# Layers 2 and 3 of a four-layer convolution stack: three strips computed after layer 2, strip copies inside the statistics chain, bulk transfers at other places and in two queues

### What does this kernel compute?

```python
# x: (8, 64, 128, 128) float32
def _gn(v, G=32, eps=1e-5):                      # group normalisation: 32 groups of 2 channels
    g = v.reshape(B_, G, C_ // G, H_, W_)
    m = jnp.mean(g, axis=(2, 3, 4), keepdims=True)
    s = jnp.var(g, axis=(2, 3, 4), keepdims=True)
    return ((g - m) / jnp.sqrt(s + eps)).reshape(v.shape)

x = x + _L0_conv_ref(_gn(x), ...)                # layers 0 and 1: before the part that is changed
x = x + _L1_conv_ref(_gn(x), ...)                # (the inverse transform of layer 1 runs inside the changed part)
x = x + _L2_conv_ref(_gn(x), alpha, beta, kernels)   # one 3x3 stencil for all channels
x = x + _L3_conv_ref(_gn(x), K)                      # one 9x9 stencil for all channels
```

### What does the change do?

`MID` goes from 15 to 12: strips 12 to 14 move from ahead of layer 2 to behind it. On TensorE strip 8 also moves ahead of `sums(2)`, and all strips up to 18 follow `sums(3)` except 12 and 13. VectorE copies out strips 6 and 7 (layer 2) and strip 12 (layer 3) inside the chain of statistics, ahead of its wait for the sums. SyncE keeps the strip DMAs, the store of group 0, two of the four loads and the spectrum; these bulk transfers now stand together after strip 11. ScalarE issues the other bulk transfers: the store of group 1 and the load that follows group 0 after it has normalised the 16 tiles, the other load and the stores of groups 2 and 3 in the next round, at tiles 0, 3 and 6 of the inverse transform. ScalarE also writes the last group of `G3` ahead of the square root of layer 2's statistics. In the ninth round SyncE stores groups 1 to 3 after the last strip.

```diff
+    if meanwhile:
+        meanwhile()
     dve.wait_ge(sums_done, turn + 1)
...
-    MID = 15
+    MID = 12
...
+        def load(eng, b, g):
+            for c in range(0, GC, 8):
+                k = GC * ORDER[g] + c
+                eng.dma_start(channels(b, g, c, 8), x1[b, :, k:k + 8, :]).then_inc(x_in[b % 3][g // 2], 16)
+
+        def replace(eng, b, g):
+
+            there = GROUPS * b + g + SLOTS
+            if there < GROUPS * B:
+                eng.wait_ge(stored[b % 2][g], 32 * (b // 2) + 32)
+                load(eng, *divmod(there, GROUPS))
+
+        def store(eng, b, g):
+            eng.wait_ge(out_done, GROUPS * b + (g + 1))
+            for c in range(0, GC, 8):
+                k = GC * ORDER[g] + c
+                eng.dma_start(out[b, :, k:k + 8, :], channels(b, g, c, 8)).then_inc(stored[b % 2][g], 16)
...
-                if 1 <= b < B - 1:
-                    sp.wait_ge(icols_done, NI * b)
-                    load_spectrum(sp, S[1 - s], t.o_sum, b + 1, s_in[1 - s])
                 if before:
                     for u in range(UNITS):
                         if u + NW < UNITS:
                             to_strip(b - 1, u + NW)
                         from_strip(b - 1, u)
-                        if u == 5 and b > 1:
-                            replace(b - 2, 2)
-                            store(b - 2, 3)
-                        if u == 11:
+                        if u == MID - 1:
+                            if b < B - 1:
+                                sp.wait_ge(icols_done, NI * b)
+                                load_spectrum(sp, S[1 - s], t.o_sum, b + 1, s_in[1 - s])
                             if b > 1:
-                                replace(b - 2, 3)
-                            store(b - 1, 0)
-                        if u == MID:
-                            replace(b - 1, 0)
-                            store(b - 1, 1)
-                        if u == 18:
-                            replace(b - 1, 1)
-                            store(b - 1, 2)
+                                replace(sp, b - 2, 2)
+                                replace(sp, b - 2, 3)
+                            store(sp, b - 1, 0)
                 if b == B:
-                    store(b - 1, 3)
+                    for g in range(1, GROUPS):
+                        store(sp, b - 1, g)
...
                         by_phase(b - 1, 1 - s, 1 + q // 4, range(2 * (q % 4), 2 * (q % 4) + 2))
+                    if b > 1:
+                        if q == 0:
+                            replace(act, b - 2, 1)
+                        if q == 3:
+                            store(act, b - 2, 2)
+                        if q == 6:
+                            store(act, b - 2, 3)
...
-                if here:
-                    std(2, b)
                 if before:
                     by_phase(b - 1, 1 - s, 3, ALL)
                 if here:
+                    std(2, b)
                     act.wait_ge(scale_done[2], b + 1)
                     for q in range(NT):
                         normalised(b, s, q)
+                    if before:
+                        store(act, b - 1, 1)
+                        replace(act, b - 1, 0)
                     std(3, b)
...
                 if before:
-                    convolve3(b - 1, range(FIRST, FIRST + 2))
+                    convolve3(b - 1, range(FIRST, FIRST + 3))
                 if here:
                     sums(2, b)
                 if before:
-                    convolve3(b - 1, range(FIRST + 2, MID))
+                    convolve3(b - 1, range(FIRST + 3, MID))
...
-            def scales(n, b, s):
+            def scales(n, b, s, units):
...
-                group_scale_steps(dve, step, ST[n], sums_done[n], pS, std_done[n], ST[n].std, b)
+                group_scale_steps(dve, step, ST[n], sums_done[n], pS, std_done[n], ST[n].std, b,
+                                  (lambda: taken(b - 1, units)) if b > 0 else None)
...
-                    scales(2, b, s)
+                    scales(2, b, s, range(FIRST, FIRST + 2))
                 if before:
-                    taken(b - 1, range(FIRST, MID))
+                    taken(b - 1, range(FIRST + 2 if here else FIRST, MID))
...
-                    scales(3, b, s)
+                    scales(3, b, s, range(MID, MID + 1))
                 if before:
-                    taken(b - 1, range(MID, UNITS))
+                    taken(b - 1, range(MID + 1 if here else MID, UNITS))
```

More of the change, by code:

```diff
@@ L645, with group_scale_steps @@
 CHAIN_SUMS, CHAIN_VAR = 3, 7
-def group_scale_steps(dve, step, s, sums_done, sums, std_done, std, turn):
+def group_scale_steps(dve, step, s, sums_done, sums, std_done, std, turn, meanwhile=None):
     ALU = mybir.AluOpType
@@ L1564, in _ @@
                 sp.dma_start(dst, src).then_inc(const_in, 16)
[L1566 to L1582, removed]
             def to_strip(b, u):
@@ L1601, in _ @@
             for g in range(GROUPS):
-                load(0, g)
+                load(sp, 0, g)
             load_spectrum(sp, S[1], t.o_sum, 1, s_in[1])
@@ L1606, in _ @@
             for n in range(GROUPS, SLOTS):
-                load(*divmod(n, GROUPS))
+                load(sp, *divmod(n, GROUPS))
             def body(b, s, here, before):
```

### What does the profiler show before the change?

How to read it: one execution, slowest core, us unless ns; L and a number is a source line. 1 busy time by engine, 2 the same in 40 slices (tenths; PEclk the granted TensorE clock), 3 DMA queues, 4 the chain that set the end, 5 groups by cost and what they waited for, 6 DMA issues and landing times. The chain is left out here.

```text
span 3851.2 us, 75188 instructions
## 1 busy us (share of the span) xinstructions
PE 3239.8 (84%) x23384; PEld 2438.4 (63%) x23384; DVE 2851.7 (74%) x4717; ACT 1421.6 (37%) x2349; POOL 2364.7 (61%) x1289
## 2 busy tenths in 40 slices
PE   0089999999999999999998665877648889888896
PEld 0068888888888888888886565666535555445552
DVE  4579999999999999999997653777445645555561
ACT  0043333333333333333331220777024344434442
POOL 0069898988898888988987000545033545545553
PEclk9999999999999999999999777899768999999998
DMA  9733333333333333333333687735834565765647
GB/s 219 154 74 94 90 98 88 98 91 98 90 96 92 95 92 95 93 93 97 90 97 73 252 202 153 203 107 138 138 125 102 128 150 131 181 154 140 163 101 189
DMA packets 600138, 478.13 MB, mean 124 GB/s; under 512 B 104656, under 2 KB 516112, under 8 KB 595088
## 3 DMA queue, kind: packets, MB, share of 16 engines
q1 hardware_dynamic: 596864, 472.57, 49.8%
q10 hardware_dynamic: 3088, 2.90, 0.4%
HBM read 258.28 MB, written 71.30 MB: 86 GB/s over the span
## 5 line engine op out<-in xcount | busy, mean ns | idle before, releaser
L415 POOL TENSOR_TENSOR c_pr<-c_pr 128x1024 f32<-128x1024 f32 x384 | 963.6, 2509 | 30.9 <-DVE c_pr L586 11.4
L586 DVE SCALAR_TENSOR_TENSOR c_pr<-c_p,b3p,c_x0o 128x512 f32<-128x512 f32 x640 | 474.9, 744 | 76.7 <-PE c_p L544 67.9
L1789 PE MATMUL s_pc<-s_gw,s_b 128*128 128x512 f32 x960 | 462.1, 633 | 68.7 <-DMA s_gw<-s_g 59.6
L595 DVE SCALAR_TENSOR_TENSOR c_py<-c_x0o,c_w,c_py 128x512 f32<-128x512 f32 x640 | 475.5, 743 | 24.1 <-ACT c_py L461 23.8
L544 PE MATMUL c_p<-c_yh,w_hi 128*128 128x512 f32 x1152 | 457.0, 397 | 7.9 <-DVE c_pr L586 6.7
L544 PE MATMUL c_p<-c_yl,w_hi 128*128 128x512 f32 x1152 | 455.6, 395 | 0.0
L544 PE MATMUL c_p<-c_yh,w_lo 128*128 128x512 f32 x1152 | 454.5, 395 | 0.0
L1289 POOL TENSOR_TENSOR r_out<-r_x,r_out 128x1024 f32<-128x1024 f32 x64 | 154.1, 2407 | 449.6 <-DVE r_out L1358 449.6
L441 POOL TENSOR_TENSOR c_xl<-c_x,c_xh 128x650 fp32r<-128x650 f32 x128 | 218.2, 1704 | 268.6 <-ACT c_xh L494 268.6
L1789 PEld LDWEIGHTS s_pc<-s_gw,s_b 128*128 128x128 f32 x960 | 187.2, 202 | 305.0 <-issue 238.5
L470 ACT ACTIVATE c_th<-c_to 128x650 fp32r (+1 forms) x128 | 95.9, 749 | 651.0 <-PE c_pf L513 569.2
(11 more groups left out here) (221 smaller groups left out, 6998.2 us busy)
## 6 DMA issues: line engine op xcount, KB each, us to landing
s_gw<-s_g SPq DMA_DIRECT2D x160, 272.0 KB, 5.5
c_x<-in_x_rows_dram SPq DMA_DIRECT2D x256, 160.0 KB, 3.2
c_x0o<-c_x0e SPq DMA_DIRECT2D x256, 130.0 KB, 2.4
st_x<-in_x_dram SPq DMA_DIRECT2D x64, 512.0 KB, 15.6
c_to<-c_te SPq DMA_DIRECT2D x256, 128.0 KB, 2.5
c_xr<-in_x_dram SPq DMA_DIRECT2D x256, 128.0 KB, 2.8
x<-c_out SPq DMA_DIRECT2D x256, 128.0 KB, 2.5
a_x<-x SPq DMA_DIRECT2D x64, 512.0 KB, 7.5
```

What stands on the lines that cost most here:

```text
L415: pool.tensor_tensor(PR[:, 2 * k:2 * k + 2, :], PR[:, 2 * k - 2:2 * k, :], PR[:, 2 * k:2 * k + 2, :], ALU.add).then_inc(add_done, 1)
L586: dve.scalar_tensor_tensor(rows(PR[:, k, :] if k < 8 else PL[:, m.s, :]), rows(p3[k % 3][:, :]), t.b3p[:, bass.ds(m.b, 1), k], shifted(m, ...
L595: dve.scalar_tensor_tensor(y, shifted(d, k), w1[:, k:k + 1], y, ALU.mult, ALU.add)\
L1789: ins = pe.matmul(pC[u % 3][:, :], B3[:, kind, quad, :], GW[:, strip_of(u)[1], :, quad:quad + QUADS], start=(quad == 0), stop=(quad == 2))
```

### What were the times without the change?

| | |
|---|---|
| time, median of 3 | 3849.71 us (3844.58 to 3856.06) |
| the profiled execution's own time | 3853.17 us |
| its span | 3851.2 us |
| granted TensorE clock, mean over the span | 0.942 |
| busy share of TensorE, VectorE, ScalarE, GpSimd | 84%, 74%, 37%, 61% |
| layer 3 matmuls (L1789) | 462.1 us busy, 68.7 us idle ahead of them, 59.6 of it for the strips' DMA |
| strip DMA into `GW` | 160 of 272 KB, 5.5 us to landing (median) |
| DMA traffic, mean | 124 GB/s |

### What was predicted before the run?

TensorE was taken to bound the rounds, its waits being what can be won. Terms 42 + 12 + 20 - 6 = 68 us, plus a few from the copies, were called 75 us: 3775 us, range 3740 to 3822.

### Did it help?

The edit saved 2.8% of the run time.

The changed kernel takes 3742.97 us (median of 4 runs, 3739.37 to 3745.8), the kernel before in the same comparison 3852.89 us (4 runs): 109.9 us less, ratio 0.9716 with a 95% interval of 0.9695 to 0.9738. The profiled execution took 3741.1 us, its span is 3738.9 us, and the mean granted clock of TensorE rose from 0.942 to 0.956.

What follows compares the result with a forecast made beforehand.

Steps and rivals of the forecast that it cites:

- How they held the strip: Near a round's end: SyncE stands until a store has landed (8.76 us), only then come last strip's way back and next strips.
- The strip wait: TensorE's wait for the first strip of a round: 58.9 us in 7 waits becomes about 17, a gain of 42.
- The wait for the sums: TensorE's wait of some 2.9 us in each of seven rounds, covered by strip 8 (2.77 us): a gain of 20.
- the slow first strip of a round: First strip after the idle time takes 4.72 us against 2.77; six times that is another 12 us gained.
- The copies inside the statistics chain: VectorE's copies inside the statistics chain may add a few us by freeing PSUM banks earlier.
- ScalarE's cost: ScalarE's load at tile 0 delays the inverse transform's second tile: 1 us allowed in six rounds, 6 us in the sum.
- The strongest way to the other side: ScalarE stands behind its bulk transfers; inverse transform and strips lose 15 us in each of seven rounds: 3880 us; slower 0.07.
- The end of the kernel: Last two stores of the ninth round bunch at the end, which SyncE's freer order about pays back.

### Why was the prediction right, and where it was too small?

The forecast was 3775 us, in a range of 3740 to 3822 us; measured were 3743 us. The direction and the place of the main gain were right, the way it comes about only in part, and the size was 35 us short.

**The main cause** is the bulk transfers that SyncE had among the last strips of a round: a load and a store behind strip 15, and another pair behind strip 18. They kept the way back of the last strips, and with it the request for the next round's first strip, so TensorE stood idle 7.25 to 8.60 us in each of six rounds and 11.4 us in the ninth. Putting only the bulk transfers where the change has them, with strips, copies and the rest as before, took the kernel from 3854.6 to 3778.6 us, 76 of the 110 us, and cut the wait from 59.6 to 8.9 us.

**How they held the strip** was only half right. The prediction let SyncE stand until a store had landed, and read 8.76 us for it. That is the store's whole time from its issue; SyncE was issuing other transfers for most of it. SyncE's own waits for such a landing (total, times, longest; 2900 to 3750 us), and what it issued behind one of them in the kernel before:

```profile
SPq L1569 <- DMA out_dram<-s_x: 9.7, 6, 2.0
```

```profile
3278.34 0.83 SPq L1569 DMA_DIRECT2D s_x<-x  x2
...
3280.32 3.66 SPq L1598 DMA_DIRECT2D s_ob<-s_ow  x1
```

So standing was at most 2.0 us of a round's delay. With the last load and store moved out of the way, keeping the wait for the landing made no difference that shows (3821.7 us against 3819.5 us without it), though there the bulk transfers behind strip 15 were still ahead. The larger part is the bulk transfers ahead of the small ones in the same queue: the load and the store of a group take some 2 us to issue (3278.34 to 3280.32 us), and one strip's way back just behind them 3.66 us, against mostly 0.8 to 0.9 us where none stands just ahead. The Trainium skill, "DMA: Bandwidth & Descriptors", section "Queues, rings and completion order", says that each DMA engine consumes a queue's descriptors in ring order; no run here shows that order itself, the rows show the late issue. Moving only the load and store behind strip 18 gave 33.6 us; the pair behind strip 15 was then still ahead of the last ways back, and that it had to go too is read from the trace, not tested alone.

**The strip wait** was forecast to shrink from 58.9 to about 17 us, a gain of 42. Over the whole stretch it went from 59.6 to 11.1 us, a gain of 48.5: strip 0 now arrives in time in every round but the ninth. Moving the bulk transfers does this by itself: with them alone moved 8.9 us were left; with only the order of strips and the copies changed 45.2 us were left.

**The wait for the sums**, forecast as a gain of 20 us, gave 17.2 (30.1 to 12.9 us). Strip 8, now ahead of the sums, covers it as said, and 0.3 to 0.4 us of it is left in five of seven rounds.

**The term that was mis-sized is the clock.** The prediction counted the slow first strip of a round, 4.72 us against 2.77 us, six times: 12 us. That came out at 13.5 us (30.5 to 17.1 us for six strips, read one by one). But the layer 3 matmuls as a whole got 30.8 us shorter (462.1 to 431.3 us busy), and the other large part the prediction put at nothing: strip 8, in the kernel before the first strip behind the wait for the sums. In seven rounds it took 33.5 us before and 19.2 us after, 14.4 us less. The stretch from the sums on in the kernel before, at a granted clock of 0.50 (columns as above):

```profile
3202.59:3206.60 4.01, 4.01 (x7) 1.94 (x8) 2.44 (x12) 2.12 (x5) 0.00 (x0) 0.50 1.05 279
```

After the change TensorE waits 0.3 to 1.4 us there, and the clock behind it is 1.00 in all seven rounds. This part comes mostly from the short wait itself and not from the long one ahead of it: with the bulk transfers alone moved, TensorE waited for strip 0 only in the ninth round, and strip 8 was still slow in five of seven rounds; with only the order of strips and the copies changed, TensorE still stood 5.0 to 7.4 us for strip 0, and the clock behind the sums was 1.00 in six of seven. The Trainium skill, "TensorE: Matmul & The Clock Gate", section "What's actually happening", says that the clock has two levels, 1.2 and 2.4 GHz, set by how busy the engine has been; the rows at 0.50 and at 1.00 agree, and a figure such as 0.59 or 0.86 is the mean of a stretch with both.

**The copies inside the statistics chain** were forecast as "a few" us. They removed 6.7 us of waits for PSUM banks that were there before (9.0 to 2.3 us), but in the changed order they are needed for far more: with them taken back the kernel took 3789.8 us, 46.8 us more, since strip 9 then waits 3.9 us for a bank in the middle of the statistics and the three strips from it on take 9.7 us instead of 8.0 us. They make the other moves possible rather than adding to them.

**ScalarE's cost**, 6 us allowed for its new issues, does not show: the first three row products of a round take 5.72 us before and after. TensorE's waits for the transform's copies on VectorE grew from 18.6 to 20.8 us, but they were 20.3 us also with the new order of strips and all bulk transfers on SyncE at their old places. The strongest way to the other side, ScalarE standing behind its own transfers, did not come about. The second queue as such is worth little: with the same transfers issued by SyncE at about the same moments the kernel took 3746.6 us. The Trainium skill, "DMA: Bandwidth & Descriptors", section "Issuing engines are not separate DMA queues", says that transfers from several engines share the same DMA engines and that only the time to issue is saved; the 3.6 us between the two kernels agree.

**The end of the kernel** was forecast as even and gave 6.3 us (22.5 to 16.2 us behind the last strip), since the last strip's way back no longer stands behind the store of group 2.

The sum of what the profiles show: 48.5 + 17.2 + 6.7 + 30.8 + 6.3 = 109.5 us, against 112.3 us between the two spans. The parts overlap as edits: the bulk transfers alone gave 76.0 us and the order with its copies alone 58.3 us, together 134, more than the 110 of both. Both shorten the wait for strip 0, and both win back clock.

Open is why, with the bulk transfers alone moved, the clock survived the wait of 2.8 us for the sums in two rounds and fell in the five others; nothing in the rows read here separates them. Open too is how the delay splits between the bulk transfers behind strip 15 and those behind strip 18, since the former were never moved alone.

### What carries over to other kernels?

A queue that serves small transfers on the critical path should have no bulk transfer in it shortly before they are due, whether or not the issuing engine waits for one; a second queue is not needed for that, only another place in the order. Each wait of TensorE should be priced with the slow matmuls behind it, the short ones too: here a strip behind a wait of 2.9 us took up to 5.33 us instead of 2.74 us. A transfer's time from issue to landing is not the time that the issuing engine stands for it. Before work is put between two waits, look at whether its buffers come free inside that stretch, since otherwise the wait only changes its name.

### What did the runs show of the hardware that was not expected?

Behind two loads and two stores of 512 KB each, just issued by the same engine, the issue of one transfer of 192 to 224 KB took 3.55 us in one kernel and 3.66 us in another, against mostly 0.8 to 0.9 us with none just ahead; the waiting is booked to the small transfer. And in one kernel, the one with the bulk transfers alone moved, nearly the same wait for the sums (2.82 and 2.84 us) was followed by a granted clock of 1.00 in one round and of 0.58 in another, with no wait for strip 0 in either round.
